# A graph-network kernel: the aggregations gather from a list of the tiles that hold edges, and add tile by tile

## The chip, the cores and the metric

One core of a Trainium2 chip runs the whole program: TensorE (PE, with its weight load PEld), VectorE (DVE), ScalarE (ACT), GpSimd (POOL) and SyncE (SP), each with its own instruction queue, synchronised by semaphores. The metric is the device time of one execution in microseconds; three executions of the kernel before gave 2791.23, 2794.37 and 2797.12 us.

## The reference, cut to what matters

```python
# x: 3125 nodes x 256; 50000 edges (src = the row summed into, dst = the row read), one weight per edge
h = x @ W ; out = segment_sum(h[dst] * w[:, None], src, 3125) + bias        # aggregation 1
# mixture of 8 experts, top 2, on the 3125 nodes
h = x @ W_in + b_in
for l in range(3):                                                           # aggregations 2, 3, 4
    pooled = segment_sum(w[:, None] * h[dst], src, 3125) + h
    h = relu(batchnorm(relu(batchnorm(pooled @ W1[l] + b1[l])) @ W2[l] + b2[l]))
# a second mixture of 8 experts, with a shared expert
```

The edges are the same in all four aggregations. The targets `dst` are drawn so that the low numbers are frequent: with the inputs of the reference, about half of the edges read one of the first 750 nodes.

## The kernel before, in words

**Sorting (`stage_prepare`).** Sources fall into 25 blocks of P = 125 nodes. Edges that read a node from 750 up are "cold"; the others are "hot", in two groups of 375 targets. That makes EB = 75 buckets, 25 cold and 50 hot. The kernel sorts the edges by bucket into tiles of 128 edges (`pg.slots`: place in the block, weight, target). `tile_starts` gives every bucket an even number of tiles (PAIR = 2) and moves the first hot tile up to a multiple of `split[1]` = ROUND = 16. Counting the reference's inputs: the 25 cold buckets hold 944 to 1067 edges, ten of them over 1024, so they have 15 x 8 + 10 x 10 = 220 tiles in pairs (padded to 224, which is 14 rounds), but only 15 x 8 + 10 x 9 = 210 that hold an edge. The hot buckets have 250 tiles, which is 16 rounds. Half of the edge columns is scattered through DRAM by POOL and the rest is placed by matmuls (`Permute`, FILLED = 560 tile columns); both end in `perm.merge`. Small chained VectorE instructions at `b == LISTS_AT` write the lengths of the lists (`pg.lists`: COLD, BOTH, EXTRA); they stand in the loop in which VectorE takes each bucket's ranks (L703).

**Cold tiles (`Aggregate`).** Each tile takes one indirect DMA, issued by POOL, that gathers 128 rows of H from DRAM into a ring G of 16 tiles (`gather_round`, L852). ScalarE stages indices and keys for four tiles with two copies (`stage`, L825 and L826) as soon as TensorE has released the ring places. VectorE makes a one-hot matrix times weight for each tile (`onehot`, L891), eight tiles ahead. TensorE multiplies (`product_four`, L877 or L883) and adds the two tiles of a pair in PSUM. VectorE adds the pair's 128x250 result into the sum (`add`, L910), at an offset that its sequencer has loaded from a table of owners (`owners`, L897: one load for four pairs). Four tiles are called "a four" below; four fours are a round. POOL issues 16 tiles a round whatever they hold.

**Aggregation 1 (`stage_aggregate_nodes`, by "node")** runs the hot list beside the cold one. Hot rounds need no gather: ScalarE makes targets (L986, L990), TensorE multiplies (L1013), VectorE adds (L1027). The order written out is: EXTRA = 16 - 14 = 2 rounds of the hot list alone, then BOTH = 14 rounds of both, then what is left of the cold one. The first three cold fours are staged ahead of all that.

**Aggregations 2 to 4 (`stage_aggregate_features`, by "feature")** run 12 merged rounds, in which TensorE also does two pieces of a dense product (`piece`) and VectorE adds each (L1200), and then plain rounds by `rounds_in_spans`, loops of four rounds with an If at each round, which are walked through to their limit when the list has ended. A block ends with a barrier of all engines (L131).

Of the kernel before, what the change touches and what calls it, by code (L numbers as in the profile page):

```python
# [52 lines left out]
PAIRS = ROUND // PAIR  # L53
COLD_TILES = (E + NT * (PAIR * SLOT - 1)) // SLOT
HOT_TILES = (E + GROUPS * NT * (PAIR * SLOT - 1)) // SLOT
EDGE_TILES = (E + EB * (PAIR * SLOT - 1)) // SLOT + ROUND - 1
FILLED = -(-EDGE_TILES // 16) * 16
EDGE_PAD = -(-(EDGE_TILES + 2 * HR) // ROUND) * ROUND
EDGE_PAIRS = EDGE_PAD // PAIR
SPAN = 4  # L60
COLD_ROUNDS, HOT_ROUNDS = -(-COLD_TILES // ROUND), -(-HOT_TILES // HR)
# [3 lines left out]
FIRST, COLD, HOTTER, BOTH, EXTRA, PAIRS_FIRST = range(6)  # L65
# [23 lines left out]
class Program:  # L89
# [19 lines left out]
    def sem(self, name, ctx=None):  # L109

        handle = (ctx or self.ctx).enter_context(self.nc.semaphore(name))
        if ctx is not None:
            self.own_sems.append(handle.num)
        return handle

# [66 lines left out]
def tile_starts(nc, step, buf, B, split=None):  # L182

    ti, tf, start = buf["ti"], buf["tf"], buf["start"]
    step(nc.vector.tensor_scalar(ti[:, 0:B], buf["ps_all"], float((PAIR if split else 1) * SLOT - 1), None, ALU.add))
# [8 lines left out]
    if split:  # L194
# [6 lines left out]
        step(nc.vector.tensor_scalar(start[:, b:B + 1], start[:, b:B + 1], tf[:, 0:1], None, ALU.add))  # L201
# [284 lines left out]
def stage_prepare(pg, x, src, dst, edge_weight, w_l0):  # L486
    nc = pg.nc
    with ExitStack() as ctx:
# [24 lines left out]
        totals = sb("totals", [SET, len(SETS), SET])  # L513
        later = counts[0:SET].rearrange("p s j -> p (s j)")[:, 0:len(SETS) * EDGE_PAIRS].rearrange(
# [11 lines left out]
               "ps_all": pg.ps[:, 7, EJ:EJ + EB]}  # L526
# [18 lines left out]
        ps_own, ps_hot = pg.ps[:, 7, 0:EDGE_PAIRS], pg.ps[0:1, 6, 0:EDGE_PAIRS]  # L545

        with pg.block() as block:
# [27 lines left out]
            def _(pool):  # L575
# [7 lines left out]
                step(g.iota(pg.tiles[:], [[PAIR, EDGE_PAIRS]], base=0, channel_multiplier=0, **f))  # L583
# [35 lines left out]
            def _(dve):  # L619
# [48 lines left out]
                tile_starts(nc, step, buf, EB, split=(NT, ROUND))  # L668
# [10 lines left out]
                for s, (first, n) in enumerate(SETS):  # L679
                    v.tensor_scalar(later[0:n, s, :], perm.tile_row[0:n, :].rearrange("p (t u) -> p t u", u=PAIR)[:, :, 0],  # L680
                                    starts[0:n, s:s + 1], None, ALU.is_ge).then_inc(s_later, 1)
                dve.wait_ge(s_oh, EB)
                for b in range(EB):
                    if b == NORM_AT:
                        norm.reciprocals(dve, step)
                    if b == LISTS_AT:
                        list_at, end = buf["start"][0:1, NT:NT + 1], buf["start"][0:1, EB:EB + 1]
                        step(v.tensor_copy(pg.lists[:, FIRST:FIRST + 1], list_at))
                        step(v.tensor_scalar(pg.lists[:, PAIRS_FIRST:PAIRS_FIRST + 1], list_at, 1.0 / PAIR, None, ALU.mult))
# [101 lines left out]
class Aggregate:  # L791
# [64 lines left out]
    def target(self, pair):  # L856
        b = pair % self.BANKS
        if self.by == "node":
            return self.pg.ps[0:P, b, 0:D]
# [1453 lines left out]
```

## Time and profile before

| | |
|---|---|
| median of three executions | 2794.37 us |
| the profiled execution | 2793.18 us, of which the span in the trace is 2791.1 us |
| sorting | 0 to 354 us |
| aggregation 1, both lists | 354 to 679 us |
| aggregations 2, 3, 4 | 1072 to 1368, 1444 to 1737, 1811 to 2105 us |
| PE, DVE, ACT, POOL busy over the span | 82%, 46%, 34%, 45% |

The profiled execution takes 2.1 us more than its span and lies 1.2 us under the median. Its shares of busy time are averages over stages with different limits, so each stage has to be read by itself.

### The profile page before, as it was taken

To read this page: it belongs to the slowest core of one execution; us is meant where nothing else is said; L and a number is where in the kernel's file an instruction comes from. 1 tells how busy PE (TensorE), PEld (TensorE's weight loads), DVE (VectorE), ACT (ScalarE), POOL (GpSimd) and SP (SyncE) were. 2 spreads that over 40 slices of the span, in tenths; PEclk is the share of its full clock that TensorE was granted. 3 is DMA by queue.
4 is the path that set the end of the run, shared out by engine and by line. 5 is a ranking of instruction groups with operands and counts; after the bars stand their busy time and mean duration, and the time that the engine had idled before them with its cause. 6 is when DMAs were issued, how large, how long until landed. Compare 5 with 4: busy or idle time off the path is not lost. (4 is left out here: it accounts for less than half of the span.)

```text
span 2791.1 us, 52462 instructions
## 1 busy us (share of the span) xinstructions
PE 2298.5 (82%) x13931; PEld 2048.3 (73%) x13931; DVE 1289.2 (46%) x3729; ACT 947.4 (34%) x2790; POOL 1267.4 (45%) x1325
## 2 busy tenths in 40 slices
PE   6999869988959766777567775678765999999999
PEld 4899868887858635777457775477663899999988
DVE  8799967876444353343434434334435512110121
ACT  5799978874002241000220000400003323323322
POOL 1477647773004354777337775177770011111051
PEclk9999989999859978999789997889986799999999
DMA  3100023332129833333223333143340579999821
GB/s 83 42 3 4 19 66 104 103 104 58 33 67 333 282 109 110 104 104 105 47 88 104 105 105 77 54 111 104 104 103 3 154 250 330 325 326 328 279 85 59
DMA packets 238318, 347.28 MB, mean 124 GB/s; under 512 B 55463, under 2 KB 187512, under 8 KB 237816
## 3 DMA queue, kind: packets, MB, share of 16 engines
q1 hardware_dynamic: 175366, 195.80, 21.7%
q0 software_dynamic: 59584, 146.82, 19.3%
q10 hardware_dynamic: 3250, 3.20, 0.4%
q8 instruction: 60, 0.98, 0.1%
q14 instruction: 58, 0.48, 0.1%
HBM read 306.68 MB, written 38.59 MB: 124 GB/s over the span
## 5 line engine op out<-in xcount | busy, mean ns | idle before, releaser
L852 POOL DMA_INDIRECT z_or_messages<-h_rows,agg_idx x672 | 638.3, 950 | 317.1 <-issue 190.4
L883 PE MATMUL ps<-z_or_messages 128*128 128x125 f32 x2688 | 381.4, 302 | 195.6 <-DMA z_or_messages<-h_rows,agg_idx 143.0
L883 PEld LDWEIGHTS ps<-z_or_messages 128*128 128x128 f32 x2688 | 360.1, 214 | 218.6 <-issue 148.4
L1533 POOL DMA_INDIRECT moe_room<-h_rows,moe_inverse x112 | 105.6, 943 | 555.7 <-PE ps L1623 391.9
L825 ACT CAST agg_idx<-slots 128x4 int32 (+1 forms) x233 | 45.8, 196 | 896.7 <-PE ps L883 475.6
L910 DVE TENSOR_TENSOR h_features<-h_features,ps 128x250 f32 x336 | 139.2, 414 | 399.7 <-PE ps L883 322.8
L1792 ACT ACTIVATE moe_room<-ps,moe_b 128x128 f32<-128x128 f32 x560 | 163.1, 367 | 364.0 <-PE ps L1635 363.8
L1635 PE MATMUL ps<-moe_room 128*128 128x128 f32 x2240 | 272.9, 277 | 5.8 <-issue 3.5
L1635 PEld LDWEIGHTS ps<-moe_room 128*128 128x128 f32 x2240 | 260.5, 193 | 12.6 <-issue 7.4
L852 POOL DMA_INDIRECT agg_room<-h_rows,agg_idx x224 | 215.2, 961 | 108.6 <-issue 65.2
L1647 PE MATMUL ps<-moe_room 128*128 128x256 f32 x1120 | 260.9, 380 | 0.9 <-issue 0.7
L613 POOL DMA_INDIRECT payloads<-pay_st,idx_st x176 | 188.6, 1071 | 136.6 <-DMA idx_st<-slot_i 85.4
L454 PE MATMUL ps<-perm_tile,perm_weighted 125*128 125x280 f32 x1792 | 231.3, 291 | 2.1 <-ACT perm_weighted L441 2.1
L454 PEld LDWEIGHTS ps<-perm_tile,perm_weighted 125*128 125x128 f32 x1792 | 231.1, 188 | 2.5 <-ACT perm_weighted L441 2.5
L891 DVE TENSOR_SCALAR z_or_messages<-col,agg_key 128x125 f32<-128x125 f32 x696 | 211.0, 362 | 26.9 <-ACT agg_key L826 26.6
L1647 PEld LDWEIGHTS ps<-moe_room 128*128 128x128 f32 x1120 | 204.3, 190 | 25.5 <-issue 0.9
L441 ACT ACTIVATE perm_weighted<-permute_room 125x128 fp32r<-125x128 f32 x672 | 213.1, 391 | 17.4 <-DVE permute_room L425 16.0
L1013 PE MATMUL ps<-hot_sources,hot_targets 128*125 128x125 f32 x1536 | 182.9, 275 | 27.9 <-ACT hot_targets L990 25.1
L1013 PEld LDWEIGHTS ps<-hot_sources,hot_targets 128*125 128x125 f32 x1536 | 178.2, 190 | 37.3 <-ACT hot_targets L990 32.5
L1853 DVE TENSOR_TENSOR moe_room<-ps,moe_b 128x256 f32<-128x256 f32 x56 | 23.8, 425 | 351.4 <-PE ps L1647 351.4
L1191 PE MATMUL ps<-z_or_places,gnn_w 128*128 (+1 forms) x312 | 91.9, 425 | 48.0 <-DMA agg_hot_rows<-h_rows 48.0
L877 PE MATMUL ps<-agg_room 128*125 128x256 f32 x448 | 111.0, 391 | 23.3 <-DMA agg_room<-h_rows,agg_idx 11.6
(317 smaller groups left out, 3577.3 us busy)
## 6 DMA issues: line engine op xcount, KB each, us to landing
moe_room<-in_L_ffn_W1p_dram SPq DMA_DIRECT2D x56, 1024.0 KB, 6.3
moe_room<-in_L_ffn_W2p_dram SPq DMA_DIRECT2D x56, 1024.0 KB, 7.2
moe_room<-in_L_ffn_w_dram SPq DMA_DIRECT2D x112, 256.0 KB, 4.8
expert_out<-moe_room SPq DMA_DIRECT2D x112, 128.0 KB, 5.3
z_or_messages<-h_rows,agg_idx POOLq DMA_INDIRECT x672, 2.8
h_rows<-moe_xn SPq DMA_DIRECT2D x10, 625.0 KB
h_rows<-layer_rows SPq DMA_DIRECT2D x48, 128.0 KB, 1.7
agg_room<-h_rows,agg_idx POOLq DMA_INDIRECT x224
```

What stands on the lines that cost most here:

```text
L441: last = self.pg.nc.scalar.activation(self.weighted[:, u, x, :], self.place[:, u, :], ACT.Copy, scale=self.parts[:, bass.ds(i * long + c, ...
L454: last = nc.tensor.matmul(self.ps[:, x // 2, h, :], self.weighted[:, u, x, :], self.tile[:, u, h * (FILLED // 2):(h + 1) * (FILLED // 2)], ...
L613: g.indirect_dma_start(pg.pay_dram, bass.IndirectOffsetOnAxis(ap=idx_st[:, h, k:k + 1], axis=0), pay_st[:, h, k, :], None).then_inc(scat[8 ...
L852: self.pg.nc.gpsimd.indirect_dma_start(self.G[:, k, :], None, self.pg.H, bass.IndirectOffsetOnAxis(ap=self.idx[:, k:k + 1], axis=0)).then_ ...
L877: last = nc.tensor.matmul(out, self.S[:, k, :], self.G[:, k, :], start=(u == 0), stop=(u == PAIR - 1))
L883: last = nc.tensor.matmul(out[:, c, :], self.G[:, k, c * 128:(c + 1) * 128], self.S[:, k, :], start=(u == 0), stop=(u == PAIR - 1))
L891: self.pg.nc.vector.tensor_scalar(self.S[:, k, :], self.pg.col[:, 0:P], self.key[:, k, 0:1], self.key[:, k, 1:2], ALU.is_equal, ALU.mult). ...
L910: nc.vector.tensor_tensor(a, a, p, ALU.add).then_inc(self.s_acc, 1)
L1013: last = nc.tensor.matmul(block_psum(h)[:, d, :], T[:, k, d * P:(d + 1) * P], S[:, k, :], start=(u == 0), stop=(u == PAIR - 1))
L1635: last = nc.tensor.matmul(self.fc1_psum(t, f), w[:, k, f * 128:(f + 1) * 128], self.xt[:, t % self.RT, k, :], start=(k == 0), stop=(k == K ...
L1647: last = nc.tensor.matmul(ps[:, 6 + t % 2, 0:D], self.hid[:, t % self.RH, f, :], w[:, f, :], start=(f == 0), stop=(f == FK - 1))
L1792: last = a.activation(self.hid[:, t % self.RH, f, :], self.fc1_psum(t, f), ACT.Gelu, bias=self.b1_sb[:, bass.ds(e, 1), f])
```

## The change

1. The cold list is padded to fours (220 tiles, `split=(NT, FOUR)`), followed by one empty four. COLD counts whole rounds (13), REST the fours behind them (3). EXTRA becomes 3, BOTH 13; hot tiles still start at 224.
2. A second list is written while sorting: `pg.live` (which tile) and `pg.owner_n` (whose), for the 210 tiles that hold edges. Aggregations 2 to 4 run from it: LIVE = 13 rounds and LIVE_REST = 1 four, 212 tiles. ScalarE's sequencer loads four tile numbers a four and makes eight copies with computed addresses instead of two.
3. In aggregations 2 to 4 each tile has its own PSUM half and its own add; owners are loaded for each four. Aggregation 1 keeps its pairs.
4. The owner tables are read out of PSUM ahead of `perm.vector` and not behind it; FILLED is 552.

```diff
-COLD_TILES = (E + NT * (PAIR * SLOT - 1)) // SLOT
+COLD_TILES = (E + NT * (PAIR * SLOT - 1)) // SLOT + FOUR - 1
+LIVE_TILES = (E + NT * (SLOT - 1)) // SLOT + FOUR - 1
-FILLED = -(-EDGE_TILES // 16) * 16
+FILLED = -(-EDGE_TILES // 8) * 8
...
-                tile_starts(nc, step, buf, EB, split=(NT, ROUND))
+                tile_starts(nc, step, buf, EB, split=(NT, FOUR))
...
+                        step(v.tensor_scalar(count(COLD), whole, 4, None, ALU.arith_shift_right))
+                        step(v.tensor_scalar(count(REST), whole, 2, None, ALU.arith_shift_right))
+                        step(v.tensor_scalar(count(REST), count(REST), 3, None, ALU.bitwise_and))
...
+                        step(v.tensor_tensor_scan(live_from[:], live_from[:], buf["zero"][:, 0:NT + 1], 0.0,
+                                                  ALU.add, ALU.add))
+                        step(v.tensor_tensor(moved[:], buf["start"][:, 0:NT], live_from[:, 0:NT], ALU.subtract))
...
+                        v.tensor_scalar(later_live, perm.tile_row[0:NT, 0:LIVE_PAD], columns[:, 0:1], None,
+                                        ALU.is_ge).then_inc(s_later, 1)
+                        step(v.tensor_scalar(count(LIVE_REST), live_from[0:1, NT:NT + 1], float(FOUR - 1), None, ALU.add))
...
                 perm.prepare(step, pay, SCATTERED)
+                dve.wait_ge(s_own, 1)
+                step(v.tensor_scalar(pg.owner_t[:], ps_own[0:1, :], -1.0, None, ALU.add))
+                step(v.tensor_scalar(pg.owner_h[:], ps_hot, float(GROUPS * N - P), None, ALU.add))
+                step(v.tensor_scalar(pg.owner_n[:], ps_live[0:1, :], float(P), -float(P), ALU.mult, ALU.add))
+                step(v.tensor_tensor(pg.live[:], ps_move, perm.tile_row[0:1, 0:LIVE_PAD], ALU.add))
                 perm.vector(dve, step, slot_f, place_f, SCATTERED)
...
+        _, tiles = self.pg.nc.values_load_multi_w_load_instructions(
+            self.pg.live[0:1, self.pg.live_at(i * ROUND + 4 * q, FOUR)], engines=(mybir.EngineType.Activation,),
+            min_val=0, max_val=EDGE_PAD - 1)
+        for k, tile in zip(range(4 * q, 4 * q + 4), tiles):
+            a.copy(self.idx[:, k:k + 1], slots[:, bass.ds(tile, 1), 2])
+            last = a.copy(self.key[:, k:k + 1, :], slots[:, bass.ds(tile, 1), 0:2])
+        last.then_inc(self.s_key, 1)
+
+    def stage_last(self, act, n, rest, staged):
+
+        for f in range(staged, 5):
+            with act.If(rest > f - 2) if f > 1 else nullcontext():
+                self.stage(act, n + f // 4, f % 4)
+
+    def last_fours(self, eng, n, rest, body):
+
+        for q in range(ROUND // FOUR - 1):
+            with eng.If(rest > q):
+                body(n, q)
...
-        for pair in (2 * q, 2 * q + 1):
-            pe.wait_ge(self.s_hot, ROUND * i + (ROUND + PAIR * (pair + 1)))
-            pe.wait_ge(self.s_acc, PAIRS * i + pair + 1)
+        for k in range(4 * q, 4 * q + 4):
+            pe.wait_ge(self.s_hot, ROUND * i + (ROUND + k + 1))
+            pe.wait_ge(self.s_acc, ROUND * i + (k // 2 * 2 + 2))
...
+        dve.wait_ge(self.s_mm, ROUND * i + (ROUND + k // 2 * 2 + 2))
         dve.wait_ge(self.s_acc, self.BANKS + t)
...
+    def add_four(self, dve, i, q, own=None):
+        own = own or self.owners(i, q)
+        tiles = PAIR if self.by == "node" else 1
+        for k in range(4 * q, 4 * q + 4):
+            if k % tiles == 0:
+                self.add(dve, i, k, own[k % FOUR // tiles], tiles)
+            if k % tiles == tiles - 1:
+                for ahead in range(k + 9 - tiles, k + 9):
+                    self.onehot(dve, i + ahead // ROUND, ahead % ROUND)
...
                 rounds(pe, n, both, COLD_ROUNDS, cold_list)
+                agg.last_fours(pe, n, rest, lambda i, q: agg.product_four(pe, i, q))
...
                 agg.rounds_in_spans(dve, n, PIECES, 0, lambda i: agg.add_round(dve, n, i))
+                agg.last_fours(dve, n, rest, lambda i, q: agg.add_four(dve, i, q))
```

**VectorE, a merged round of aggregation 2.** Before, its first four opened with the load of owners (`owner_n`; ISA and REGISTER_ALU are the sequencer's own) and had one add (`h_features`) and two one-hots (`z_or_messages`) for each pair; the last row is the next load, behind two fours:

```order
L897 TENSOR_LOAD owner_n
L897 ISA x8
...
L910 TENSOR_TENSOR h_features<-h_features,ps 128x2x125
L889 ISA
L890 REGISTER_ALU
L891 TENSOR_SCALAR z_or_messages<-col,agg_key 128x125 x2
L904 REGISTER_ALU
L910 ISA
L910 TENSOR_TENSOR h_features<-h_features,ps 128x2x125
L890 REGISTER_ALU
L891 TENSOR_SCALAR z_or_messages<-col,agg_key 128x125 x2
```

Now the same four has an add and a one-hot for each tile, of which the second and third stand here, and the load of the next owners follows at its end:

```order
L970 TENSOR_TENSOR h_features<-h_features,ps 128x2x125
L948 REGISTER_ALU
L949 TENSOR_SCALAR z_or_messages<-col,agg_key 128x125
L964 REGISTER_ALU
L970 ISA
L970 TENSOR_TENSOR h_features<-h_features,ps 128x2x125
L948 REGISTER_ALU
L949 TENSOR_SCALAR z_or_messages<-col,agg_key 128x125
...
L958 ISA
L958 TENSOR_LOAD owner_n
L958 ISA x8
```

A four has four adds where it had two, and a load of four owners stands in front of every four, not of every second one.

**ScalarE, the staging of one four in aggregation 2.** Before, two copies of four columns each:

```order
L825 COPY agg_idx<-slots 128x4
...
L826 COPY agg_key<-slots 128x8
```

Now, a load of four tile numbers and then four times a pair of one-column copies, of which the first two stand here:

```order
L869 TENSOR_LOAD live_tiles
L869 ISA x8
L873 ISA
L873 COPY agg_idx<-slots 128x1
L874 ISA
L874 COPY agg_key<-slots 128x2
L873 ISA
L873 COPY agg_idx<-slots 128x1
```

The staging of a four has moved behind a register load, and its last copy, which tells POOL and VectorE, is the eighth.

## Rows read from the trace of the kernel before

**Rows 1.** The page, part 1: busy time and share of the span.

```profile
PE 2298.5 (82%) x13931; PEld 2048.3 (73%) x13931; DVE 1289.2 (46%) x3729; ACT 947.4 (34%) x2790; POOL 1267.4 (45%) x1325
```

**Rows 2.** Busy by stretch (us, length, engines; PEclk, DMA, GB/s): aggregations 2 and 4.

```profile
1075.00:1368.50 293.50, 214.76 (x1312) 197.87 (x1312) 117.95 (x369) 17.57 (x111) 212.65 (x224) 0.90 0.40 107
...
1811.30:2105.00 293.70, 215.82 (x1312) 198.97 (x1312) 113.93 (x368) 16.19 (x110) 212.64 (x224) 0.88 0.38 103
```

**Rows 3.** The gathers' line, L852: durations, starts; time to landing.

```profile
L852 POOL DMA_INDIRECT z_or_messages<-h_rows,agg_idx x672: 942/946/1079, 1075.0 to 2090.9; - x168
...
DMA to landing us min/median/max: 2.7/2.8/5.7
```

**Rows 4.** Timeline of a merged round, aggregation 2 (start, us, engine, what, [idle <-releaser]).

```profile
1152.37 1.95 PE L883 MATMUL ps<-z_or_messages 128*128 128x125 f32 x16
...
1153.57 0.41 DVE L910 TENSOR_TENSOR h_features<-h_features,ps 128x250 f32 x1 [3.32 <-PE ps L883]
...
1154.45 0.41 DVE L910 TENSOR_TENSOR h_features<-h_features,ps 128x250 f32 x1
1154.55 0.20 ACT L825 CAST agg_idx<-slots 128x4 int32 x1 [4.89 <-DVE z_or_messages L891]
...
1165.44 0.95 POOL L852 DMA_INDIRECT z_or_messages<-h_rows,agg_idx  x1 [0.30 <-issue]
```

**Rows 5.** The same round: piece add to next add, and VectorE's sequencer between (L897, L905).

```profile
1162.78 0.48 DVE L1200 SCALAR_TENSOR_TENSOR h_features<-ps,gnn_b,h_features 128x250 f32 x1 [2.47 <-PE ps L1194]
1165.58 0.42 DVE L910 TENSOR_TENSOR h_features<-h_features,ps 128x250 f32 x1 [2.32 <-issue]
...
L897 DVEq FUSED_REGOPS  x5: 64/183/190, 1163.5 to 1164.8; - x5
...
L905 DVEq EVENT_SEMAPHORE  x2: 21/21/21, 1166.0 to 1166.9; - x2
```

**Rows 6.** Timeline of the end of aggregation 2.

```profile
1354.66 0.95 POOL L852 DMA_INDIRECT z_or_messages<-h_rows,agg_idx  x1 [0.30 <-issue]
...
1360.41 3.54 PE L883 MATMUL ps<-z_or_messages 128*128 128x125 f32 x16 [3.53 <-DMA z_or_messages<-h_rows,agg_idx]
...
1364.08 0.42 DVE L910 TENSOR_TENSOR h_features<-h_features,ps 128x250 f32 x1 [0.78 <-PE ps L883]
...
1368.52 0.68 DVE L2057 BATCH_NORM_STATS2 layer_st<-h_features 128x6 f32<-128x500 f32 x1 [3.52 <-PEq L131]
```

**Rows 7.** Timeline of the start of aggregation 2.

```profile
1073.85 0.20 ACT L825 CAST agg_idx<-slots 128x4 int32 x1 [5.65 <-PEq L815]
...
1075.03 1.07 POOL L852 DMA_INDIRECT z_or_messages<-h_rows,agg_idx  x1 [44.42 <-ACT agg_key L826]
```

**Rows 8.** Aggregation 1: its two hot-only rounds (L990), gathers, and the end.

```profile
L990 ACT ACTIVATE hot_targets<-hot_targets,ones x28: 590/594/611, 359.9 to 387.8; 128x375 f32<-128x375 f32 x28
...
395.20 0.94 POOL L852 DMA_INDIRECT agg_room<-h_rows,agg_idx  x1 [21.24 <-ACT agg_key L826]
...
663.77 0.95 POOL L852 DMA_INDIRECT agg_room<-h_rows,agg_idx  x1 [0.30 <-issue]
...
679.58 0.43 DVE L1151 TENSOR_TENSOR X<-X,bias_l 125x256 f32<-125x256 f32 x1 [3.41 <-PEq L131]
```

**Rows 9.** Sorting: list instructions, permute matmuls (L454), SP's end (L131), merge.

```profile
60.12 0.13 DVE L688 CAST lists<-edges_start 1x1 int32<-1x1 f32 x1
...
61.99 0.15 DVE L699 TENSOR_TENSOR lists<-row 1x1 int32<-1x1 f32 x1
...
L454 PE MATMUL ps<-perm_tile,perm_weighted x1786: 285/291/299, 109.8 to 340.0; 125*128 125x280 f32 x199
...
L131 SPq DRAIN  x1: 7/7/7, 347.2 to 347.2; - x1
...
349.18 0.45 DVE L722 TENSOR_SCALAR owner_t<-ps 1x296 int32<-1x296 f32 x1
...
350.64 1.15 DVE L478 TENSOR_TENSOR slots<-slots,permute_room 128x560 f32<-128x560 f32 x1
```

More of the change, by code:

```diff
@@ L114, in sem, with live_at @@
         return handle
+    def live_at(self, first, n):
+        first = self.nc.s_assert_within(first, 0, LIVE_PAD - n, skip_runtime_bounds_check_because=(
+            "the tiles with edges lie inside the tables of their places and owners for any inputs"))
+        return bass.ds(first, n)
     def pairs_at(self, first, n):
@@ L200, in tile_starts @@
         step(nc.vector.tensor_tensor(tf[:, 0:1], tf[:, 0:1], start[:, b:b + 1], ALU.subtract))
[L201 removed]
+        step(nc.vector.tensor_scalar(start[:, b:B + 1], start[:, b:B + 1], tf[:, 0:1], float(n), ALU.add, ALU.add))
 def bucket_bases(nc, step, dve, oh, cum, J, B, buf, tot_ready, tot_done):
@@ L686, in _ @@
                     if b == LISTS_AT:
-                        list_at, end = buf["start"][0:1, NT:NT + 1], buf["start"][0:1, EB:EB + 1]
-                        step(v.tensor_copy(pg.lists[:, FIRST:FIRST + 1], list_at))
-                        step(v.tensor_scalar(pg.lists[:, PAIRS_FIRST:PAIRS_FIRST + 1], list_at, 1.0 / PAIR, None, ALU.mult))
-                        step(v.tensor_scalar(pg.lists[:, COLD:COLD + 1], list_at, 1.0 / ROUND, None, ALU.mult))
+                        list_at, end, whole = buf["start"][0:1, NT:NT + 1], buf["start"][0:1, EB:EB + 1], buf["ti"][0:1, 0:1]
@@ L1037, in _ @@
             def _(act):
-                n, extra, first, both = (agg.rounds(act, k) for k in (COLD, EXTRA, FIRST, BOTH))
+                n, rest, extra, first, both = (agg.rounds(act, k) for k in (COLD, REST, EXTRA, FIRST, BOTH))
                 act.sem_inc(s_dst, by_act(HR))
@@ L1067, in _ @@
                 pg.clear_used(pool)
-                n = agg.rounds(pool)
-                agg.rounds_in_spans(pool, n, 0, 0, lambda i: agg.gather_round(pool, n, i))
+                agg.gathers(pool)
             @block.tensor
             def _(pe):
-                n, extra, both = (agg.rounds(pe, k) for k in (COLD, EXTRA, BOTH))
-                pe.sem_inc(agg.s_mm, PAIRS)
+                n, rest, extra, both = (agg.rounds(pe, k) for k in (COLD, REST, EXTRA, BOTH))
+                pe.sem_inc(agg.s_mm, ROUND)
                 pe.sem_inc(s_mm, AHEAD)
@@ L1093, in _ @@
                 rounds(pe, n, both, COLD_ROUNDS, cold_list)
+                agg.last_fours(pe, n, rest, lambda i, q: agg.product_four(pe, i, q))
             @block.vector
             def _(dve):
-                n, extra, first, both = (agg.rounds(dve, k) for k in (COLD, EXTRA, PAIRS_FIRST, BOTH))
+                n, rest, extra, first, both = (agg.rounds(dve, k) for k in (COLD, REST, EXTRA, PAIRS_FIRST, BOTH))
                 dve.sem_inc(s_src, HR)
@@ L1211, in _, with stage_round @@
             def _(act):
-                n = agg.rounds(act)
-                agg.rounds_in_spans(act, n, 0, 1, lambda i: agg.stage_round(act, n, i))
+                n, rest = agg.rounds(act), agg.rounds(act, REST)
+                def stage_round(i):
+                    with act.If(n > i):
+                        for q in range(4):
+                            agg.stage(act, i, q)
+                agg.rounds_in_spans(act, n, 0, 0, stage_round)
+                agg.stage_last(act, n, rest, 0)
             @block.gpsimd
```

226 lines of the change are left out of this document (118 added, 108 removed).

## The prediction, made before the changed kernel was run

> **What bounds the kernel now.** The page's shares come first, and they mislead: GpSimd is busy for 45% of the span, TensorE for 82% [rows 1]. They average over stages, so the busy time by stretch is read next. In aggregations 2 to 4 GpSimd's share is the same 212.6 us of 293.5 each time [rows 2], and TensorE's granted clock is 0.88 to 0.90, so TensorE has gaps. The gathers' own line says why: one takes 946 ns [rows 3], and the timelines put another 0.30 us of "issue" ahead of each [rows 4, 6], which is no wait for anybody. Per layer 224 gathers run from 1075.03 to 1355.6 [rows 6, 7], so one starts every 280.6 / 224 = 1.25 us and a four takes 5.01 us. In a merged round the other engines keep pace with that: TensorE's products of a four take 1.95 us, VectorE sits idle for 3.3 us before its add, ScalarE for 4.9 us before its copies [rows 4]. The wait that ends last in these stages is the one for GpSimd's next gather; the number of gathers is the time. Aggregation 1 is the same from 395.20 to 663.77: 212 gathers in 268.6 us, 1.27 us each [rows 8]. Ahead of it GpSimd idles for 21.24 us, since the ring is full while two rounds of the hot list run alone [rows 8].
>
> **Aggregations 2 to 4: fewer gathers.** 224 become 212 in each: 12 x 1.25 = 15.0 us less a layer, if GpSimd stays the bound. What could end that is VectorE and ScalarE, which both get more to do for each four.
>
> VectorE. An owner load keeps its sequencer from 1163.5 to 1165.0, 1.5 us for four values [rows 5], and now stands in every four, not in every second. Adds are now single, and each waits for the one before: that add ends at 1165.58 + 0.42 = 1166.00, and the wait is over at 1166.0 [rows 5]. With 0.04 us to see it and some 0.16 us for the address and the issue, adds follow each other every 0.63 us at best. The upper bound is today's step from add to add with two one-hots between, 1154.45 - 1153.57 = 0.88 us [rows 4]; now only one lies between, so I take 0.63. From a four's last add to the next one's first, about 0.3 + 1.5 + 0.3 = 2.1 us. A plain four is then 3 x 0.63 + 2.1 = 4.0 us of 5.01. A merged round has two piece adds as well. From a piece add to the next add today's row gives 2.80 us with the load and the loop's turn inside [rows 5]; I take 2.9 with the turn and 2.5 without, and 0.74 us from a four's last add to the piece add. The round: 4 x 1.9 (adds) + 2 x 2.1 + (0.74 + 2.5) + (0.74 + 2.9) = 18.7 us, against 20.0 us of GpSimd. It fits, with 1.3 us to spare. By the upper bound of the step, 4 x 2.64 instead of 4 x 1.9, it is 21.7 us and does not fit: that is the rival below. One-hots are eight tiles ahead and PSUM banks four pairs, so VectorE may lag some 5 us for a while without holding up TensorE.
>
> ScalarE. Staging is two copies now; it becomes the load of four numbers (1.5 us by VectorE's row, nothing faster has a row) and eight copies 0.10 to 0.20 us apart (one lasts 0.20) [rows 4]: 2.3 to 3.1 us of 5.01, so it keeps pace. The latency is covered in mid-list: today's copies for a four stand at 1154.55 and its first gather at 1165.44 [rows 4], 10.9 us later; 2.3 us of that go. At a layer's start nothing covers it. The first gather follows the first staging at once (1073.85, 1075.03) [rows 7], so it starts 2.3 us later (1.9 to 3.5, with a second list length to load): +2.3 a layer.
>
> The end of a layer. The last gather starts at 1354.66, its product at 1360.41, the last add at 1364.08, the next block's first instruction at 1368.52, with 3.52 us of idle VectorE before it [rows 6]: the sequencer walks through empty rounds. The new last four stands behind that walk, which falls into the wait for its gather. What is left behind its last add is two failing Ifs and the barrier, about 1.5 us, and a pair's second add costs 0.63. Instead of 4.4 us from a pair's first add to the next block I expect 0.63 + 0.4 + 1.2 = 2.2: -2.2 a layer (0 to -3.5). GpSimd's own walk is covered by the same lead that covers the staging.
>
> Sum for a layer: -15.0 + 2.3 - 2.2 = -14.9, three layers **-44.8 us**.
>
> **Aggregation 1.** Here the shorter rounding costs something. COLD is 13 rounds, so the hot list's 16 rounds have 3 by themselves, not 2, and the ring (12 tiles staged ahead) stays full through all of them. Two took 28 instructions of ScalarE from 359.9 to 388.4 [rows 8], 14.25 us each, so the restart of the gathers (395.20) comes 14 us later. One four less is 4 x 1.27 = -5.1. The last gather is then at about +9. The end gets shorter: today 15.8 us lie between the last gather's start and the next block [rows 8]; landing is 5.7 of them [rows 3], the rest the product, two hot products, their adds and the walk (3.41 us idle). The last four is now a product, two adds and some Ifs: 4.6 us behind the landing, not 10.1. -5.5 (0 to -7). Together **+3.5 us** (+2 to +9).
>
> **Sorting.** The new list takes 17 more chained small instructions on VectorE. The eleven of today take 61.99 + 0.15 - 60.12 = 2.0 us [rows 9], 0.18 each; with some wider ones I take 3.5 us, and one more in `tile_starts` 0.2. TensorE has four banks of ranks ahead and then waits, so both chains behind it are 3.7 us later: the scatter, over at 347.2 (SP's end), and the permute matmuls. These gain: 1786 of them from 109.8 to 340.0 are 129 ns each [rows 9]; if that goes with the columns (276, not 280) it is 1.8 ns x 1792 = 3.3 us, if not 0; I take 3.0. TensorE's longer owner matmuls ahead of them cost 1.2. The moved owner reads free 350.64 - 349.18 = 1.5 us ahead of the merge [rows 9]; in their new place VectorE waits for TensorE anyway. The merge can start at 349.2 + 3.7 + 1.2 - 3.0 = 351.1 by the one chain and 347.3 + 3.7 = 351.0 by the other, against 350.64: **+0.4 us** (-1.5 to +4).
>
> **Sum.** -44.8 + 3.5 + 0.4 = -40.9. The profiled execution takes 2793.18 us (2.1 beyond its span) and lies 1.2 under the median of 2794.37; 2794.4 - 40.9 = **2753.5 us**, 1.5% faster. A measurement of this kernel can tell about 0.2% (5.6 us) from no change.
>
> **A rule that speaks against it.** What the rows show is that gathers keep to 942 to 1079 ns, median 946 [rows 3], with VectorE at work beside them. The mean is 212.65 us / 224 = 949 ns [rows 2]; if its 7 ns over the least were all VectorE's doing and doubled with the adds, 212 gathers would lose 1.5 us a layer, 4.5 in all: 2758 us. The Trainium skill (SBUF — State Buffer, section "SBUF: two separate sides") says that GpSimd writes a gather's descriptors through a port pair that a VectorE instruction in a 2-port mode locks for its whole length. Rows and rule do not contradict each other, as the adds read PSUM; the price is the one just given.
>
> **Rivals.**
> - *VectorE becomes the bound and the kernel gets slower.* Place: the 36 merged rounds. Price: with 0.88 us from add to add a round takes 21.7 us, 1.7 over GpSimd's 20.0, which is 20 us a layer and 61 in all: 2753.5 + 61 = 2814.5 us. It decides from a round of 20.0 + 40.9 / 36 = 21.2 us. For it: the round of 18.7 is 93% of what there is, and its sequencer steps are partly estimates. Against: 0.88 had two one-hots in it.
> - *VectorE binds a little:* rounds of 20.5 us, since TensorE's slow moments (granted clock 0.88 to 0.90) make VectorE wait for pieces and only 1.3 us a round is there to catch up. +0.5 x 36 = 18: 2771 us.
> - *GpSimd is slowed by the added VectorE work:* 2758 us, above.
> - *The lists don't shorten what counts:* if a layer were set by its dense pieces, 12 gathers less would return nothing, and the costs stay: 2794.4 + 3.9 + 3 x 2.3 - 6.6 = 2798.6. TensorE's gaps speak against it.
>
> **How the numbers follow.** The forecast has 0.73, the slight VectorE bound 0.12, the slowed GpSimd 0.05, the full VectorE bound 0.07, no return 0.03. The bounds of the unknown costs (starts +2 to +3.5, ends 0 to -3.5 a layer, aggregation 1 +2 to +9, sorting -1.5 to +4) put the forecast between 2745 and 2767; with the slight bound the range reaches to 2772, and 2743 at the low end leaves little out. Faster by over 0.2%: 0.73 + 0.12 + 0.05 = 0.90, less 0.01 for the far end of the slight bound. Within 0.2%: 0.04. Slower: 0.07.
>
> **What would show it.** 212 gathers a layer, still 1.25 us apart, with 0.30 us of "issue" before each: GpSimd is still the bound. If VectorE's line shows idle time before its adds that ends with TensorE, the 18.7 us stand; adds that wait on "issue", with GpSimd waiting for keys, mean the rival. First gather 2.3 us further from the block's start; the next block 2 us closer to the last add. Aggregation 1: GpSimd idle for about 35 us, not 21, and the stage 3.5 us longer. The merge at 351. The prediction is wrong if merged rounds take over 20.3 us, or if what I put down as covered (GpSimd's walk of empty rounds, the staging) shows as gaps between gathers.

## The result, and the profile after

The changed kernel takes **2758.57 us** (median of 4 runs, 2757.67 to 2762.32) beside 2795.74 (2791.23 to 2798.63) for the kernel before on the same chip: a ratio of 0.987, 95% interval 0.9854 to 0.9885. The forecast was 2753.5 us in a range of 2743 to 2772. The difference of the medians is 37.2 us, where 40.9 were worked out. The profiled executions differ by 35.4 us of span (2791.1 and 2755.7). By stage, each read from one block's start to the next, they moved as follows:

| stage | before, us | after, us | moved | forecast |
|---|---|---|---|---|
| sorting | 354.6 | 357.6 | +3.0 | +0.4 |
| aggregation 1 | 324.8 | 334.2 | +9.4 | +3.5 |
| shares and first mixture | 393.1 | 392.4 | -0.7 | 0 |
| aggregations 2 to 4 | 295.9, 295.9, 296.0 | 281.9, 280.2, 281.8 | -43.9 | -44.8 |
| dense work between, last mixture | 830.7 | 827.5 | -3.2 | 0 |

The page's engine shares and the busy times of aggregations 2 and 4, which answer to [rows 1, 2]:

```profile
PE 2280.5 (83%) x13781; PEld 2027.1 (74%) x13781; DVE 1389.5 (50%) x4006; ACT 1049.0 (38%) x3759; POOL 1224.0 (44%) x1285
```

```profile
1084.20:1366.10 281.90, 205.59 (x1264) 190.07 (x1264) 152.99 (x459) 50.07 (x440) 200.79 (x212) 0.91 0.38 106
1789.70:2071.50 281.80, 211.73 (x1264) 196.50 (x1264) 147.50 (x458) 50.09 (x440) 200.81 (x212) 0.87 0.36 102
```

VectorE is busy 34 to 35 us longer in a layer and ScalarE 32 to 34, and the layer is 14 us shorter: both grew in time that nobody waits for. GpSimd went from 212.65 to 200.79 us, which is 12 gathers. Their line on the page, 947 ns beside 949, and one start of them in aggregation 2, which answers to [rows 7]:

```profile
L902 POOL DMA_INDIRECT z_or_messages<-h_rows,agg_idx x636 | 602.4, 947 | 314.2 <-issue 164.5
```

```profile
1089.45 1.08 POOL L902 DMA_INDIRECT z_or_messages<-h_rows,agg_idx  x1 [48.24 <-ACT agg_key L874]
1090.83 0.95 POOL L902 DMA_INDIRECT z_or_messages<-h_rows,agg_idx  x1 [0.30 <-issue]
```

The 0.30 us of "issue" (time in which the engine waits for nothing that the profile shows) stands ahead of each gather as before; 212 starts are 1.252 us apart and no two over 1.4. The first one stands 5.3 us behind the block's start and not 2.5. In a merged round VectorE's timeline now reads (adds L970, piece adds L1262):

```profile
1249.54 0.42 DVE L970 TENSOR_TENSOR h_features<-h_features,ps 128x250 f32 x1 [1.34 <-PE ps L941]
1249.87 0.34 DVE L949 TENSOR_SCALAR z_or_messages<-col,agg_key 128x125 f32<-128x125 f32 x1
1250.13 0.41 DVE L970 TENSOR_TENSOR h_features<-h_features,ps 128x250 f32 x1
...
1252.07 0.48 DVE L1262 SCALAR_TENSOR_TENSOR h_features<-ps,gnn_b,h_features 128x250 f32 x1
1254.52 0.42 DVE L970 TENSOR_TENSOR h_features<-h_features,ps 128x250 f32 x1 [1.97 <-PE ps L941]
```

Adds follow each other in 0.59 to 0.62 us (0.63 forecast), and from a piece add to the next add are 2.45 us (2.5).

### The profile page after: what moved, and what is told of

Its sections match the earlier page's. It is cut to its first block and busy times, and to the rows that moved or that the text cites. A ratio compares the mean times of both kernels' runs of the same rounds, so it can differ in the third digit from the quotient of the medians.

```text
span 2755.7 us, 58509 instructions
## 1 busy us (share of the span) xinstructions
PE 2280.5 (83%) x13781; PEld 2027.1 (74%) x13781; DVE 1389.5 (50%) x4006; ACT 1049.0 (38%) x3759; POOL 1224.0 (44%) x1285
## 5 line engine op out<-in xcount | busy, mean ns | idle before, releaser
L902 POOL DMA_INDIRECT z_or_messages<-h_rows,agg_idx x636 | 602.4, 947 | 314.2 <-issue 164.5
L941 PE MATMUL ps<-z_or_messages 128*128 128x125 f32 x2544 | 363.2, 303 | 175.9 <-DMA z_or_messages<-h_rows,agg_idx 98.1
L941 PEld LDWEIGHTS ps<-z_or_messages 128*128 128x128 f32 x2544 | 344.9, 215 | 195.9 <-DVE h_features L970 128.2
L970 DVE TENSOR_TENSOR h_features<-h_features,ps 128x250 f32 x636 | 263.1, 414 | 328.9 <-PE ps L941 176.9
L873 ACT CAST agg_idx<-slots 128x1 int32 x660 | 126.3, 191 | 699.8 <-DVE z_or_messages L949 371.3
L949 DVE TENSOR_SCALAR z_or_messages<-col,agg_key 128x125 f32<-128x125 f32 x660 | 234.7, 358 | 38.2 <-ACT agg_key L874 38.2
L464 PE MATMUL ps<-perm_tile,perm_weighted 125*128 125x276 f32 x1792 | 228.4, 289 | 2.2 <-ACT perm_weighted L451 2.2
L1048 ACT ACTIVATE hot_targets<-hot_col,hot_key 128x375 f32<-128x375 f32 x224 | 124.5, 596 | 0.3 <-ACT hot_key L1040 0.3
```

The source lines that it names most:

```text
L464: last = nc.tensor.matmul(self.ps[:, x // 2, h, :], self.weighted[:, u, x, :], self.tile[:, u, h * (FILLED // 2):(h + 1) * (FILLED // 2)], ...
L873: a.copy(self.idx[:, k:k + 1], slots[:, bass.ds(tile, 1), 2])
L902: self.pg.nc.gpsimd.indirect_dma_start(self.G[:, k, :], None, self.pg.H, bass.IndirectOffsetOnAxis(ap=self.idx[:, k:k + 1], axis=0)).then_ ...
L941: last = nc.tensor.matmul(out[:, c, :], self.G[:, k, c * 128:(c + 1) * 128], self.S[:, k, :], start=True, stop=True)
L949: self.pg.nc.vector.tensor_scalar(self.S[:, k, :], self.pg.col[:, 0:P], self.key[:, k, 0:1], self.key[:, k, 1:2], ALU.is_equal, ALU.mult). ...
L970: nc.vector.tensor_tensor(a, a, p, ALU.add).then_inc(self.s_acc, tiles)
```

## The two places that cost more than forecast

**Sorting.** The instructions that count the lists end at 65.14 - 59.68 = 5.5 us from their start, 3.4 more than before, as forecast. What follows is not. VectorE's and TensorE's timelines around them (rank copies L740, rank matmuls L787), and the windows (us, length, busy PE, PEld, DVE, ACT, POOL; granted clock):

```profile
64.96 0.14 DVE L736 TENSOR_SCALAR lists<-lists 1x1 int32<-1x1 int32 x1
65.14 3.02 DVE L740 COPY_PREDICATED ranks<-A_hot,ps 125x400 f32<-125x400 uint16 x6
70.22 1.94 DVE L740 COPY_PREDICATED ranks<-A_hot,ps 125x400 f32<-125x400 uint16 x3 [2.06 <-PE ps L788]
```

```profile
65.79 0.59 PE L787 MATMUL ps<-A_hot,tri 125*125 125x400 f16 x1 [3.55 <-DVE ranks L740]
66.18 0.54 PE L788 MATMUL ps<-base,halves 114*125 114x400 f16 x1
```

```profile
62.00:64.00 2.00, 0.24 (x2) 0.00 (x0) 1.60 (x11) 0.91 (x2) 0.00 (x0) 1.00 0.21 60
64.00:66.00 2.00, 0.21 (x1) 0.21 (x2) 1.83 (x8) 0.00 (x0) 0.00 (x0) 0.72 0.07 25
66.00:68.00 2.00, 2.00 (x7) 1.46 (x7) 2.00 (x5) 0.16 (x1) 0.00 (x0) 0.50 0.00 0
68.00:70.00 2.00, 2.00 (x7) 1.38 (x6) 0.15 (x1) 0.58 (x2) 0.00 (x0) 0.50 0.00 0
```

TensorE has run out of banks and waits 3.55 us for VectorE. Then it works at a granted clock of 0.50 (its level of 1.2 GHz), a rank matmul takes 0.54 us and not 0.33, and VectorE waits for it in turn. In the kernel before, TensorE had no such gap and the clock stood at 1.00 through these windows:

```profile
64.00:66.00 2.00, 2.00 (x13) 1.63 (x13) 1.88 (x5) 1.05 (x3) 0.00 (x0) 1.00 0.16 50
66.00:68.00 2.00, 2.00 (x13) 1.63 (x12) 1.47 (x4) 1.17 (x4) 0.00 (x0) 1.00 0.21 64
```

(That the clock has two levels, and falls to the lower one after an idle stretch, is also what the Trainium skill says, TensorE: Matmul & The Clock Gate, section "Part 1: The HAM clock gate"; the trace agrees for this gap.) The last rank copies end at 98.07 us where they ended at 92.29: +5.8, not +3.7. In the nine kernels below that keep the row of list instructions, TensorE's gap is 3.54 to 3.56 us each time and the copies end 5.0 to 6.2 us later than before; the stretch of lower clock behind the gap is shorter in most of them. Another stretch of lower clock (0.61 and 0.54 in the windows from 102 to 106 us) makes the projections 1.0 us longer. TensorE was busy for 1.92 and 2.00 us of the two windows ahead of it, so this fall followed no idle stretch, and its cause stays open. The longer owner matmuls cost 0.9 (1.2 forecast). The permute matmuls win back 2.9 of the 3.0 forecast (231.3 to 228.4 us), the owner reads 1.5. In the kernels below whose sorting differs by a small instruction or two at most it takes 358.1 to 359.5 us, so +3.0 is at the low end.

**The end of aggregation 1**, which answers to the last two rows of [rows 8]: the last gather, and VectorE and TensorE behind it.

```profile
675.52 0.95 POOL L902 DMA_INDIRECT agg_room<-h_rows,agg_idx  x1 [0.30 <-issue]
```

```profile
678.68 0.34 DVE L1065 TENSOR_SCALAR hot_sources<-col,hot_key 128x125 f32<-128x125 f32 x1
684.45 0.42 DVE L970 TENSOR_TENSOR X<-X,ps 125x256 f32 x1 [5.43 <-issue]
...
691.99 0.42 DVE L1213 TENSOR_TENSOR X<-X,bias_l 125x256 f32<-125x256 f32 x1 [0.33 <-PEq L139]
```

```profile
675.53 5.40 PE L937 MATMUL ps<-agg_room 128*125 128x256 f32 x16 [4.28 <-DVE agg_room L949]
685.27 3.09 PE L937 MATMUL ps<-agg_room 128*125 128x256 f32 x8 [4.34 <-DVE agg_room L949]
```

VectorE does nothing that the profile counts for 5.43 us, and waits for nobody: its sequencer walks through the empty rounds of the shared loop and loads owners. This now stands ahead of **three** fours, and each brings the one-hots that TensorE needs: TensorE waits 4.34 us for them. So from the last gather to the next block are 16.4 us, not the 10.3 of the prediction.

## The experiments

Each kernel is the changed one with the edit shown, and its median is to be held against 2758.6 us. The brackets give the range of its four runs, and then its ratio to the kernel before with the 95% interval. The medians of the kernel before beside these runs are 2794.3 to 2796.6 us, so totals that differ by 2 us tell nothing by themselves. Stage times are those of the profiled execution.

**1. The list instructions one by one.**

```
                for b in range(EB):
...
-                    if b == LISTS_AT:
-                        step(v.tensor_copy(count(FIRST), list_at))
...
+                    if b >= LISTS_AT and chores:
+                        chores.pop(0)()
```

> The changed kernel, with the instructions that count the lists given out one to each bucket of the rank loop from bucket 30 on, instead of all 31 in a row. VectorE does the same work. Theory (the block of 5.3 us in a row leaves TensorE without a free bank for 3.55 us, its clock then stands at 0.5 for six us, and VectorE in turn waits for it): given out singly they fall into VectorE's 0.53 us of idle time per three buckets, the granted clock stays 1.0, the rank copies end at 92.3 us and not at 98.07, sorting gets 5.8 to 6.8 us shorter, the kernel takes 2752 us beside 2758.6. Rival (VectorE's time is on the path wherever it stands): sorting and kernel as before within 0.5 us.

2751.29 us (2749.06 to 2756.07; 0.9848, 0.9829 to 0.9866). The instructions are 28, not 31. Sorting takes 351.9 us, 5.7 less than after and 2.7 less than before. The same VectorE work, in windows that answer to those above, and the end of the rank copies:

```profile
64.00:68.00 4.00, 4.00 (x25) 3.28 (x23) 3.65 (x11) 2.43 (x6) 0.00 (x0) 1.00 0.20 59
68.00:72.00 4.00, 4.00 (x24) 3.29 (x23) 3.68 (x13) 2.33 (x7) 0.00 (x0) 1.00 0.22 64
```

```profile
90.09 1.67 DVE L739 COPY_PREDICATED ranks<-A_hot,ps 125x400 f32<-125x400 uint16 x3 [0.53 <-PE ps L787]
```

TensorE has no gap, the clock stays at 1.00 up to 110 us, and the copies end at 91.8 us, 6.3 us sooner than with the instructions in a row and 0.5 sooner than before the change. (The permute matmuls lose about 1.5 us of this again, as the clock is 0.66 from 110 to 115 us.) The instructions cost nothing where they lie in VectorE's idle time, and some 6 us in a row. This is shown.

**2. No walk ahead of the last fours of aggregation 1.**

```
-                rounds(dve, both, 0, BOTH_ROUNDS, both_lists)
+                with dve.Fori(0, 13) as i:
+                    both_lists(i)
```

> The changed kernel, with VectorE's loop over the rounds that both lists share in the first aggregation cut to this input's 13 rounds, so that it walks through no empty ones ahead of the last three fours. Theory (the walk of some 4.6 us stands ahead of the last fours, and TensorE waits for VectorE's one-hots): the last gather's distance to the next block falls from 16.4 to about 12 us, the kernel from 2758.6 to 2754 us. Rival (the end waits for the last gathers to land, and the walk is hidden in that): no change, 2758.6 us.

2751.22 us (2747.73 to 2752.66; 0.9841, 0.9824 to 0.9857). The last gather starts at 679.14, the next block at 686.4: 7.3 us, not 16.4.

```profile
679.14 0.95 POOL L902 DMA_INDIRECT agg_room<-h_rows,agg_idx  x1 [0.30 <-issue]
```

```profile
684.36 0.42 DVE L970 TENSOR_TENSOR X<-X,ps 125x256 f32 x1 [1.31 <-PE ps L937]
...
686.47 0.43 DVE L1214 TENSOR_TENSOR X<-X,bias_l 125x256 f32<-125x256 f32 x1 [0.33 <-PEq L139]
```

That is 9.1 us less, twice what was expected, and TensorE's granted clock in the last two windows of five us is 0.80 and 1.00 where it was 0.71 and 0.50. But not all of the 9.1 is a gain: the last gather came 2.2 us later in this execution, and the stage as a whole is 6.9 shorter (327.3 us). The stage is the better measure. In the seven other kernels that leave this aggregation alone the end varies from 13.8 to 16.4 us with the place of the last gather, while the stage keeps to 333.1 to 334.5 us. So the walk costs 5.7 to 7.1 us. The edit also drops the If ahead of each of the 13 rounds on VectorE; the gathers did not come sooner by it. The walk's place is shown to be the cost.

**3. How many gathers, with the same single adds.**

```
-  step(v.tensor_scalar(count(LIVE_REST), live_from[0:1, NT:NT + 1], float(FOUR - 1), None, ALU.add))
+  step(v.tensor_scalar(count(LIVE_REST), live_from[0:1, NT:NT + 1], float(ROUND - 1), None, ALU.add))
   step(v.tensor_tensor(pg.live[:], ps_move, perm.tile_row[0:1, 0:LIVE_PAD], ALU.add))
+  step(v.memset(pg.live[:, 212:], float(FILLED - 1)))
```

> The changed kernel, with the list of tiles that hold edges rounded up to 16 and not to 4: 224 gathers in each feature layer as before the change, each still added singly; the 12 more tiles are empty ones. Theory (one gather each 1.252 us is the time of a layer): 12 x 1.252 = 15.0 us more a layer, 45 in all: 2804 us (2800 to 2808). Rival (the layers got shorter because products and adds now go tile by tile, not because there are fewer of them): less than 15 us come back, 2774 us or under.

2825.51 us (2825.32 to 2832.4; 1.0118, 1.0098 to 1.0137): 67 more, not 45. Layers took 303.2, 303.0 and 303.1 us. The gathers did cost 15 a layer (the last start moved by 14.8 to 15.0), but 6.4 to 8.0 more lie behind it. TensorE's fours at the end of aggregation 3:

```profile
1739.45 3.77 PE L942 MATMUL ps<-z_or_messages 128*128 128x125 f32 x16 [2.56 <-DMA z_or_messages<-h_rows,agg_idx]
1746.07 3.77 PE L942 MATMUL ps<-z_or_messages 128*128 128x125 f32 x16 [2.85 <-DMA z_or_messages<-h_rows,agg_idx]
1752.63 3.77 PE L942 MATMUL ps<-z_or_messages 128*128 128x125 f32 x16 [2.78 <-DMA z_or_messages<-h_rows,agg_idx]
```

They come 6.6 us apart though GpSimd issues four in 5.0 (1738.08 to 1743.08). So the empty tiles, whose 128 entries all name one row, were replaced by a tile that holds edges. Its messages are then added twelve times too often, so this kernel's sums are not those of the reference:

```
-  step(v.memset(pg.live[:, 212:], float(FILLED - 1)))
+  step(v.memset(pg.live[:, 212:], 100.0))
```

> As live_sixteens, but the 12 more tiles of a feature layer are not empty ones, all of whose 128 entries name the same row of the table: all 12 are tile 100, whose entries name many rows. (Its messages are thereby added 12 times more, to the last block's sums.) In live_sixteens the layers took 21 to 23 us more, not 15, and GpSimd issued its gathers 1.251 us apart to the end; the last three fours reached TensorE 6.6 us apart. Theory (a gather whose entries all name one row moves more slowly than GpSimd issues it, and the last 14 of them pile up): with other rows the 7 us a layer go, and the 12 gathers cost their 15.0 us: 2804 us. Rival (the 7 us are the empty rounds that VectorE walks through ahead of the next block): 2825 us again.

2805.76 us (2798.32 to 2808.19; 1.0027, 1.0016 to 1.0038). Layers of 297.1, 295.7 and 296.3: +15.2, +15.5 and +14.5, together 45.2 where 45.1 stood. The fours come 5.06 us apart again:

```profile
1733.92 3.44 PE L942 MATMUL ps<-z_or_messages 128*128 128x125 f32 x16 [2.40 <-DVE h_features L971]
1738.98 2.04 PE L942 MATMUL ps<-z_or_messages 128*128 128x125 f32 x16 [1.63 <-DMA z_or_messages<-h_rows,agg_idx]
```

Two things are shown. A gather is 1.25 us of a layer. And a gather whose 128 entries all name one row takes some 1.65 us to move (6.6 / 4), longer than the 1.25 us in which GpSimd issues the next, so that 14 in a row pile up. The kernel before shows it too: its last four gathers of a layer are all filling, and in aggregation 2 they land 4.2 to 5.5 us after their starts, where the median is 2.8.

**4. VectorE's room in a merged round.**

```
         own = own or self.owners(i, q)
+        if self.by == "feature" and q in (0, 2):
+            self.owners(i, q)
```

> The changed kernel, with the owners of the first and the third four of every round of a feature layer loaded twice: 2 x 1.5 = 3.0 us more a round on VectorE's sequencer, nothing else. Theory (a merged round takes VectorE 18.7 us of GpSimd's 20.0): 21.7 us a merged round, 1.7 x 36 = 61 us more, 2820 us. If VectorE is the bound already (rival of the prediction), 3.0 x 36 = 108 us more, 2867 us. If its round is 17 us or less, nothing: 2759 us. The surplus over 36 tells what VectorE's round is.

2823.67 us (2822.01 to 2827.5; 1.0105, 1.0087 to 1.0122): +65, expected +61. The layers take 302.3, 302.0 and 303.2. The first add of the third four, in three rounds in a row, comes 21.2 us apart and waits on "issue" alone:

```profile
1639.87 0.42 DVE L970 TENSOR_TENSOR h_features<-h_features,ps 128x250 f32 x1 [2.89 <-issue]
...
1661.07 0.42 DVE L970 TENSOR_TENSOR h_features<-h_features,ps 128x250 f32 x1 [2.89 <-issue]
...
1682.30 0.42 DVE L970 TENSOR_TENSOR h_features<-h_features,ps 128x250 f32 x1 [2.90 <-issue]
```

21.2 less the two loads of 1.5 is 18.2 us for the changed kernel's merged round on VectorE (18.7 in the prediction). The surplus of a layer is 20.4 to 21.8 us. Of it, 1.2 x 12 = 14.4 us are lag of the merged rounds and 4.5 us the three loads in the fours behind them; 1.5 to 3 us are not accounted for. The last gather starts 6 to 7.5 us later, and the end behind it takes 26 to 27 us and not 11 to 12.5. With one load a round and not two (`q == 0`):

> The changed kernel, with the owners of the first four of every round of a feature layer loaded twice, 1.5 us more a round (more_loads had 3.0, and the three layers took 63.6 us more, which over 36 merged rounds is 1.8 a round over GpSimd's 20.0: 18.8 without the loads). Theory: 18.8 + 1.5 = 20.3 us a merged round, 0.3 x 36 = 11 us more at most, 2759 to 2770 us. Rival (VectorE was the bound in part of the rounds already, and each load costs its length there): 1.5 x 36 = 54 us more, 2812 us.

2767.77 us (2766.35 to 2770.31; 0.9912, 0.9892 to 0.9932): +9, inside what was expected. Gathers keep to 1.252 us and only the layers' ends grow (layers of 284.9, 282.7 and 283.2). So the gathers begin to suffer between 1.5 and 3 us more per round: 20.0 - 18.2 = 1.8 us, where the prediction had 1.3 to spare.

**5. The first aggregation's own list.**

```
-                tile_starts(nc, step, buf, EB, split=(NT, FOUR))
+                tile_starts(nc, step, buf, EB, split=(NT, ROUND))
```

(with the sizes of the tables and the offset of the hot list that follow from it)

> The changed kernel, with the cold list of the first aggregation rounded up to sixteens again (14 rounds, none left over, 2 rounds of the hot list alone); the feature layers keep their own list in fours. Theory (the shorter rounding costs the first aggregation 9.4 us: 14.8 us of a third hot round ahead, one four less, and a walk that now stands ahead of the last fours): the first aggregation takes 325 us and not 334, the kernel 2749 us beside 2758.6. Rival (the 9.4 us come from VectorE's owner loads and buffers as they now are): no change.

2767.22 us (2762.76 to 2769.96; 0.9894, 0.9873 to 0.9916): slower, not 9 us faster. The aggregation does shrink, from 334.2 to 330.4, not to 325. GpSimd's long wait is 21.4 us again, but the last adds and the walk behind them end 19.7 us after the last gather's start (15.8 before the change). The walk is longer by the Ifs of the left-over fours (4.34 us of idle VectorE, 3.41 before), and VectorE's last hot adds come 3 us later behind the last gather; why they do is not shown. And sorting takes 361.9 us with wider tables (280 permute columns, 293 ns each, not 276 and 289). The expectation failed in both; only the 14 us of the third hot round came back.

**6. The hot list's rounds apart.**

```
+            with eng.Fori(0, 3) as o:
+                hot_list(o * 6)
+                with eng.Fori(0, 5) as s:
+                    i = o * 5 + s
+                    with eng.If(both > i):
+                        both_lists(i, o + 1)
```

> The changed kernel, with the three rounds that the hot list has for itself not in a row ahead of the shared ones, but one ahead of each five shared rounds. Theory (only the first four fours fit into the ring, so GpSimd idles for 36.5 us while three hot rounds run; behind later hot rounds the ring gives it 15 us of work, and the shared rounds leave the other engines 1 to 1.6 us each to catch up): GpSimd's idle time ahead falls to about 8 us, some 7 of each later hot round's 14.25 us are regained, the first aggregation takes 318 us, not 334, and the kernel 2743 us. If the shared rounds have no slack at all: 2757 us. If they have much: 2730 us.

2744.27 us (2741.74 to 2746.56; 0.981, 0.9788 to 0.9832). The aggregation takes 313.1 us, 21.1 less (318 was expected): the last gather comes 18.3 us sooner, and the end behind it is 2.8 shorter. The total gained less, 14.3 us. The kernels before and after had one long wait of GpSimd there, 21.24 and 35.50 us; this one has two, of 8.11 and 9.19, each at a hot round:

```profile
413.03 0.94 POOL L902 DMA_INDIRECT agg_room<-h_rows,agg_idx  x1 [35.50 <-ACT agg_key L867]
```

```profile
487.81 0.95 POOL L902 DMA_INDIRECT agg_room<-h_rows,agg_idx  x1 [8.11 <-ACT agg_key L867]
...
597.94 0.94 POOL L902 DMA_INDIRECT agg_room<-h_rows,agg_idx  x1 [9.19 <-ACT agg_key L867]
```

(the first of the changed kernel, the others of this one).

**7. The end of a layer.** First the two filling tiles of the last four were given 128 different rows:

```
+  step(v.memset(pg.live[:, 210:212], float(FILLED - 1)))
+  step(v.tensor_copy(pg.slots[:, FILLED - 1, 2:3], pg.part[:]))
```

> The changed kernel, with the two empty tiles that fill a feature layer's last four taken from a tile whose entries name 128 different rows (weights zero), not 128 times the same one. Theory (the last four lands 4.6 us after its last gather's start, where a gather of many rows lands in 2.8): 1.8 us less a layer, 2753 us beside 2758.6. Rival: two such gathers cost nothing, 2758.6 us.

2762.13 us (2760.67 to 2768.76; 0.9871, 0.985 to 0.9892): nothing gained; layers of 281.5, 282.3 and 282.4. (In the kernels that leave the layers alone they take 279.7 to 282.5 us.) Then the walk of VectorE and TensorE was taken out:

```
-                agg.rounds_in_spans(dve, n, PIECES, 0, lambda i: agg.add_round(dve, n, i))
+                agg.add_round(dve, n, PIECES)
```

> The changed kernel, with the loop over the rounds behind the twelve that carry a dense piece cut to the one round that this input has, on VectorE and TensorE, in the feature layers alone. In pad_rows the last four's data came sooner, but VectorE was still walking through empty rounds: its add before stood at 1715.10, the next at 1722.37, and TensorE waited for its one-hots. Theory (walk and slow landing lie beside each other at a layer's end, each about as long): taking away the walk alone gives 0 to 1 us a layer, 2755.5 to 2758.6 us. Rival (the walk alone decides the end): 3 us a layer, 2750 us.

2755.15 us (2753.74 to 2757.45; 0.9865, 0.9844 to 0.9885). Layers of 279.6, 279.2 and 279.5, together 5.6 us less, between the two expectations; the total moved by 3.4. Beside all the kernels that leave the layers alone the gain is 2 us a layer on average, and 0.5 beside the shortest.

**8. Together**: the edits of experiments 1 and 6 and the second of 7, then with the first of 7 as well.

> The changed kernel with three of the edits: the instructions of the lists given out over the rank loop, the hot list's three rounds apart, no walk through empty rounds in the feature layers. If the gains add up: 2744.3 - 5.8 - 1 = 2737.5 us. If the gain in sorting only moves the wait: 2743 us.

> As together, with the two filling tiles of a feature layer's last four naming 128 different rows as in pad_rows. Theory (each of slow landing and walk hid the other; with both gone the end of a layer is a landing of 2.8 us, four products and their adds): 2 to 3 us less a layer than together, 2730 us. Rival (the slow landing never mattered): as together, 2737.5 us.

2728.34 us (2724.95 to 2731.02; 0.9767, 0.9746 to 0.9789) and 2726.94 us (2726.56 to 2730.35; 0.9767, 0.9746 to 0.9787). The gains add up by stage: sorting 352.0, aggregation 1 313.2, layers 279.5, 279.2, 279.2, together 32.6 us less than after the change, as in the single kernels (5.7, 21.1 and 5.6). The 2737.5 us that were expected had been worked out from totals and with 1 us for the layers. It beats both kernels, by 2.3% and 1.1%; the edits of 6 and the second of 7 hold for this input's counts only. The different rows again give nothing. TensorE does start its last four sooner, 2.88 us behind the last gather's start (1677.10) and not 4.58 (1678.57), as expected; but VectorE then waits at the block's end:

```profile
1683.15 3.77 PE L940 MATMUL ps<-z_or_messages 128*128 128x125 f32 x16 [4.80 <-DMA z_or_messages<-h_rows,agg_idx]
```

```profile
1679.98 3.66 PE L942 MATMUL ps<-z_or_messages 128*128 128x125 f32 x16 [3.03 <-DMA z_or_messages<-h_rows,agg_idx]
```

```profile
1687.23 7.45 DVE L2131 BATCH_NORM_STATS2 layer_st<-h_features 128x6 f32<-128x500 f32 x14 [2.17 <-PEq L139]
```

(the first of together, the others of together_padded). The trace has GpSimd's own last instruction of the block, a drain, ending 9.83 us behind the start of its last gather, in every layer of both kernels, and the block ends right behind it. This is no fixed length. The drains at the end of aggregation 3 (duration in ns, start in us), of the kernel before, of the changed one and of the second kernel of experiment 3 (live_sixteens_real), whose last gathers start at 1723.61, 1707.05 and 1736.02:

```profile
L131 POOLq DRAIN  x1: 13407/13407/13407, 1716.3 to 1716.3; - x1
L139 POOLq DRAIN  x1: 18969/18969/18969, 1697.9 to 1697.9; - x1
L139 POOLq DRAIN  x1: 10155/10155/10155, 1729.3 to 1729.3; - x1
```

They end 6.1, 9.8 and 3.5 us behind the last gather. So GpSimd's end moved with the change, from 6.0 to 6.2 us in the layers before to 9.8, and it is 3.5 us in live_sixteens_real, where a tile that holds edges stands at the list's end. That the filling names one row is not the reason, or not alone, as it ends at 9.84 in the first kernel of experiment 7 (pad_rows) too. The reason stays open.

## Why the prediction was right, and where its steps missed

- **GpSimd is the bound, a gather 1.25 us**: shown (3). 212 gathers at 1.252, and 12 more a layer cost 45.2 us in three layers. The rival in which the lists don't shorten what counts falls with that.
- **VectorE fits, 18.7 us a merged round of 20.0**: 18.2 by the loads of experiment 4, and the rival with 0.88 us from add to add falls with the 0.59 measured. VectorE as a slight bound falls too: there is no gap over 1.4 us between gathers.
- **GpSimd slowed by VectorE**: a gather's mean is 947 ns beside 949. The adds read PSUM, and the rule of the Trainium skill (SBUF — State Buffer, section "SBUF: two separate sides") that was weighed has no price here. That the total of 2758.6 us is the very figure of this rival is a coincidence.
- **Start of a layer +2.3**: 5.3 - 2.5 = +2.8, within 1.9 to 3.5.
- **End of a layer -2.2**: from 13.7 to 12.5 us, -1.2 (-2.2 and -1.5 in the other two). The walk does not fall wholly into the wait for the last four's gather: without it the three layers are 5.6 us shorter in all (7). I had also put GpSimd's end down as covered. So it is as long as the walk stands, but it moved from 6 to 9.8 us behind the last gather, and it leaves no more than the 10.0 us of experiments 7 and 8.
- **Aggregation 1, restart +14**: 413.03 - 357.6 is 55.4 us, against 40.6: +14.8. The last gather at +8.7 (forecast +9).
- **Aggregation 1, the end -5.5**: this step failed. It is +0.7. I gave the last four a product, two adds and some Ifs, and left out that the walk of the shared loop stands ahead of all three left-over fours on VectorE, with one-hots behind it that TensorE needs. Experiment 2 takes the walk away, and 6.9 us of the stage with it.
- **Sorting +0.4**: +3.0 here. The list's own time was right (3.4 of 3.5); the step that failed is "both chains behind it are 3.7 us later". They were 5.8 later, as TensorE ran dry and its clock fell. That four banks of ranks were ahead was known; that TensorE's last matmul of them would end 2.6 us into the 5.5 (62.24 by its 3.55 us of idle time ahead of 65.79) was not worked out. Experiment 1 shows it.
- **The sum**: the two misses, 6.2 and 2.6 us, are both late. In the first mixture, the dense work and the last mixture 3.9 us less were measured, which I did not foresee and can't explain. The last mixture takes between 684.1 and 686.6 us in all these executions, and 684.1 is the changed kernel's. These 3.9 us hid a part of the misses, and that is luck.
- **Two sums on the way** are off, without consequence here: the upper bounds of all costs add up to 2773 us, not 2767, and 20.0 + 40.9 / 36 is 21.1, not 21.2.

## What to carry to other kernels

A gain that is a count times the bound engine's period can be forecast closely: 12 gathers a layer cost 15.2, 15.5 and 14.5 us, where 15.0 was worked out. What is lost around it is found at the edges, where one engine's small instructions stand in a row ahead of work that another engine needs. Ask of each such row of instructions how long the buffers behind it last, and if that is less than the row, deal it out between the pieces of a loop that has idle time. Rounds that feed nothing to the bound engine belong singly between others, so that its ring of staged work outlasts each.

## What the runs showed of the hardware

- A gather of 128 times the same row takes about 6.6 / 4 = 1.65 us to move when several follow each other (live_sixteens); gathers of an edge tile's rows keep to the 1.25 us at which they are issued (live_sixteens_real).
- VectorE's sequencer took 5.43 us for three empty rounds, some Ifs and an owner load. It is idle time that the profile puts down to "issue".
- GpSimd's drain ends 9.8 us behind the start of its last gather in the changed kernel's layers, 4.2 in its aggregation 1, 6.0 to 6.3 in all four aggregations of the kernel before, and 3.5 in the layers of live_sixteens_real. Why these differ stays open.
- In sorting, 3.55 us of idle TensorE were followed by about five and a half us at the lower clock (66 to 71.5 us), in a stretch where it is nearly the bound. A second fall, at 102 us, had no idle stretch ahead of it.
